# The transposing transfers of an FFN tile's rows: from SP's queue to ACT's

## The chip, the cores and the metric

The kernel runs on one core of a Trainium2 chip. The metric is the device time of one execution in microseconds; several executions are timed and the median is taken. One execution was profiled, and all rows below are from it. TensorE is called PE in the rows, VectorE DVE, ScalarE ACT, GpSimd POOL and SyncE SP; an engine's name with a q is its sequencer, which issues DMAs among other things.

## The reference

A macaron block on x of 4 x 2048 tokens by 256: half a mixture-of-experts FFN, local and global attention, and half the FFN again, with the same weights.

```python
x = x + 0.5 * ffn(layernorm(x), Wr, W1, W2)
x = x + attention(layernorm(x), Wqkv, bqkv, Wout, bout, Wg, bg)
x = x + 0.5 * ffn(layernorm(x), Wr, W1, W2)

# ffn: 8 experts, each token goes to its best 2, an expert takes at most cap tokens
probs = softmax(xf @ Wr)
topk_probs, topk_experts = top_k(probs, 2)
for e in range(8):
    vals, idx = top_k(where(token has e, its gate, -inf), cap)
    y = y.at[idx].add(gate[:, None] * (relu(xf[idx] @ W1[e]) @ W2[e]))
```

## The kernel before

The program is a row of phases: a router, the first FFN, the projection to queries, keys and values, the attention, a second router and the second FFN. The change lies in `ffn_phase` (L911), which is built twice, once for each FFN.

The router has written lists of (token, gate, scale, shift), one list for each expert. The FFN takes them in tiles of 256 entries (two halves of 128 rows), all of one expert. 64 tiles are always there; up to 7 more run if they are in use, and in the profiled execution 4 of them do, so that each FFN runs 68 tiles, 136 in all. Each engine has its own loop over tiles (`tile_loop`, L954); the second FFN has tiles 0 and 1 written out ahead of the loop. Everything is double-buffered by the tile's parity b.

One tile n goes this way:

- SP loads its list into `wanted` (three tiles ahead) and once more into `entry` (for the scatter at the end).
- DVE makes row numbers of it (`sources`, L1179), POOL gathers the rows of x with an indirect DMA for each half (`gather`, L1041).
- ACT normalises the gathered rows with the list's scale and shift (`normalise`, L1146).
- DVE splits them into a high and a low fp16 part (`split_tokens`, L1186).
- Two transposing DMAs, one for each half, turn the parts into `xT` (`turn_tokens`, L998). SP issues them.
- TensorE does the first product in 48 matmuls (L1105), in four pairs of 128 hidden columns, then ACT applies Relu to each pair (L1159) and DVE takes the low part of it (L1197).
- TensorE does the second product in 48 matmuls (L1119); ACT scales it by the gate into `y` (L1168), and POOL scatters `y` with an accumulating DMA for each half (L1060).

Rows are prepared two tiles ahead: while TensorE works on tile n, ACT normalises the rows of tile n+2 between its first Relus, DVE splits them after its four low parts, and the transfers of tile n+2 are issued. SP's order in one tile is: read two list positions, load `entry` of tile n when the scatter of tile n-2 has landed, load `wanted` of tile n+3 when tile n+1 has been normalised, then wait for the split of tile n+2 and for TensorE's first half of tile n (which reads the buffer that the transfers overwrite), and issue the transfers. ACT's order in one tile is: Relu, normalise half 0, Relu, normalise half 1, Relu, Relu, then wait for TensorE's second half, scale.

Ahead of the loop, SP loads the lists of tiles 0 and 1, in the second FFN also the ends of all eight lists (`load_tails`, L975), then issues the transfers of tile 0, loads the list of tile 2, and issues the transfers of tile 1. In the second FFN it then waits until DVE has replaced unused entries in the list ends, which needs a count that TensorE makes after the first half of tile 0, stores the eight list ends again (L1035), waits until they have landed, and enters the loop. ACT, ahead of the loop, normalises the four halves of tiles 0 and 1. TensorE passes the time until the first tile with 32 matmuls whose result isn't used (`stir`, L1136).

No other part of the kernel uses transposing DMAs. ACT's queue is also used for a few loads ahead of the attention (L1673) and of the second router (L271).

Of the kernel before, what the change touches and what calls it, by code (L numbers as in the profile page):

```python
# [9 lines left out]
P = 128  # L10
# [900 lines left out]
def ffn_phase(nc, ctx, c, scratch, which, x_src, acc_d):  # L911
# [5 lines left out]
    two = range(2)  # L917
    PAIRS_F = KF // 2
# [5 lines left out]
    parts = [m.sb(f"parts{b}", [P, HALVES, 2, D], FP16) for b in two]  # L924
    xT = [m.sb(f"xT{b}", [P, 2, KD, SLOTS], FP16) for b in two]
# [5 lines left out]
    def both(name):  # L931
        return [m.sem(f"{name}{b}") for b in two]

    wanted_in, source_ready, normal = both("wanted_in"), both("source_ready"), both("normal")
    entry_in, high_ready, split, turned = both("entry_in"), both("high_ready"), both("split"), both("turned")
    summed, y_ready = both("summed"), both("y_ready")
    x_in, added = c[f"x_in{which}"], c[f"added{which}"]
    hidden = [m.sem(f"hidden{f}") for f in range(PAIRS_F)]
# [15 lines left out]
    def tile_loop(eng, body, between=None):  # L954


        peeled = 0 if spare_rows else 1
        for n in range(2 * peeled):
            body(n, n // 2, n % 2)
        with eng.Fori(peeled, FULL_TILES // 2) as i:  # L960
            for b in two:
                body(2 * i + b, i, b)
        if between is not None:
            between()
        with ExitStack() as nested:
            for n in range(FULL_TILES, TILES):
                used = eng.value_load(c["in_use"][0:1, n:n + 1], min_val=0, max_val=1)
                nested.enter_context(eng.If(used > 0))
                body(n, n // 2, n % 2)
# [5 lines left out]
    def load_tails(eng, experts):  # L975
        rows = {}
        for e in experts:
            rows[e] = tail_rows(eng, e)
            eng.dma_start(tail[:, e, :, :], rows[e]).then_inc(tail_in, 16)
        return rows  # L980

    def follows(n, by):

        return not isinstance(n, int) or n + by < TILES

    with nc.Block() as block:
        @block.sync
        def _(sp):
            def first_entry(n):
                return sp.value_load(c["start_of"][0:1, bass.ds(n, 1)], min_val=0, max_val=LIST_PAD)  # L990

            def load_entries(dst, n, done, start=None):
                if start is None:
                    start = first_entry(n)
                sp.dma_start(dst[:, :, :],
                             list_d[bass.ds(start, SLOTS), :].rearrange("(h p) e -> p h e", p=P)).then_inc(done, 16)

            def turn_tokens(i, b, n):  # L998
                sp.wait_ge(split[b], i + 1)
                sp.nop(nofuse=True)  # L1000
                if n is not None:
                    sp.wait_ge(hidden[PAIRS_F - 1], n + 1)
                sp.nop(nofuse=True)
                for h in two:
                    sp.dma_start_transpose(
                        xT[b][:, :, :, h * P:(h + 1) * P].rearrange("p a k n -> p (a k) n"),
                        parts[b][:, h, :, :].rearrange("p a d -> p (a d)")).then_inc(turned[b], 16)

            def tile(n, i, b):
                start = first_entry(n)  # L1010
                if follows(n, 3):
                    later = first_entry(n + 3)
                for h in two:
                    sp.wait_ge(added[b][h], 16 * i)
                sp.nop(nofuse=True)
                load_entries(entry[b], n, entry_in[b], start)
                if follows(n, 3):
                    sp.wait_ge(normal[1 - b], i + b + 1)
                    sp.nop(nofuse=True)
                    load_entries(wanted[1 - b], n + 3, wanted_in[1 - b], later)  # L1020
                if follows(n, 2):
                    turn_tokens(i + 1, b, n)

            for b in two:
                load_entries(wanted[b], b, wanted_in[b])
            if not spare_rows:
                rows = load_tails(sp, range(EXPERTS))
            turn_tokens(0, 0, None)
            load_entries(wanted[0], 2, wanted_in[0])
            turn_tokens(0, 1, None)  # L1030
            if not spare_rows:
                sp.wait_ge(tail_ready, 1)
                sp.wait_ge(wanted_in[0], 32)
                for e in range(EXPERTS):
                    sp.dma_start(rows[e], tail[:, e, :, :]).then_inc(tail_out, 16)  # L1035
                sp.wait_ge(tail_out, 16 * EXPERTS)
            tile_loop(sp, tile)

        @block.gpsimd
# [103 lines left out]

        @block.scalar
        def _(act):
            def normalise(i, b, h):  # L1146
                if h == 0:
                    act.wait_ge(wanted_in[b], 16 * i + 16)
                act.wait_ge(x_in[b][h], 16 * i + 16)
                ins = act.activation(x[b][:, h, :], x[b][:, h, :], ACT.Identity,  # L1150
                                     scale=wanted[b][:, h, 2:3].bitcast(FP32),
                                     bias=wanted[b][:, h, 3:4].bitcast(FP32))
                if h == 1:
                    ins.then_inc(normal[b], 1)

            def tile(n, i, b):
                for f2 in range(PAIRS_F):
                    act.wait_ge(hidden[f2], n + 1)
                    act.activation(hT[b][0][:, 2 * f2:2 * f2 + 2, :].rearrange("p f n -> p (f n)"),  # L1159
                                   psH[f2][:, :], ACT.Relu).then_inc(h_hi[f2], 1)  # L1160
                    if f2 < 2 and follows(n, 2):
                        normalise(i + 1, b, f2)
                act.wait_ge(summed[b], i + 1)
                act.wait_ge(entry_in[b], 16 * i + 16)
                for h in two:
                    act.wait_ge(added[b][h], 16 * i)
                for h in two:
                    ins = act.activation(y[b][:, h, :], psY[b][:, h * D:(h + 1) * D], ACT.Copy,  # L1168
                                         scale=entry[b][:, h, 1:2].bitcast(FP32))
                ins.then_inc(y_ready[b], 1)  # L1170

            for b in two:
                for h in two:
                    normalise(0, b, h)
            tile_loop(act, tile)

        @block.vector
# [945 lines left out]
```

## Time and profile before

| what | us |
|---|---|
| median of 3 runs | 2917.14 (2916.94 to 2918.19) |
| the profiled execution, its own time | 2916.47 |
| its span, first to last instruction | 2914.7 |
| TensorE busy with matmuls | 2530.3 (87% of the span) |
| ACT busy | 1606.0 (55%) |
| first FFN, first to last matmul of L1105 and L1119 | about 221 to 937 |
| second FFN, the same | about 2174 to 2901 |

The profiled execution is 0.67 us below the median, and its own time is 1.8 us longer than its span. DMA issues are not counted as an engine's busy time; they stand in the rows of its sequencer (SPq, ACTq). A row of the timeline shows start, duration, engine, line, operation and tiles; what stands in brackets is how long the engine sat idle before, and what ended that.

### The profile page before, as it was taken

Reading aid. Unit: us, or ns where it says so; the run is one execution under the profiler, and the core shown is the slowest. Engines: PE = TensorE matmul, PEld = TensorE weight load, DVE = VectorE, ACT = ScalarE, POOL = GpSimd, SP = SyncE. Lnnn points to the kernel's source line nnn. Section 1 sums busy time; section 2 is a strip of 40 time slices with the busy share of each in tenths; the row PEclk is TensorE's granted clock in tenths of the full one; section 3 lists DMA queues with packets and bytes.
Section 4 is the critical chain, followed back from the end, with each engine's and each line's share of the span. In section 5 each row is a group of like instructions: output and inputs, shape, how many; then the busy total and the mean of one; then the engine's idle time right before and its main releaser. Section 6 shows DMA issues by size and latency. Waiting matters only on the chain. (4 is left out here: it accounts for less than half of the span.)

```text
span 2914.7 us, 86760 instructions
## 1 busy us (share of the span) xinstructions
PE 2530.3 (87%) x26651; PEld 2158.5 (74%) x26652; DVE 1711.4 (59%) x4734; ACT 1606.0 (55%) x3519; POOL 1692.5 (58%) x1906
## 2 busy tenths in 40 slices
PE   5549999999998685888888888868848999999998
PEld 4438888888887353777777777756637888888887
DVE  6763333333333585899999999957843333333333
ACT  6733333333343463888889888857723444434433
POOL 5754444444554343688888888845744555544454
PEclk7659999999999898899999999989969999999999
DMA  8524444444444587344444444425514444444444
GB/s 251 187 85 73 76 76 76 76 76 76 75 75 74 148 209 161 88 96 92 102 93 98 96 94 109 94 72 197 183 49 67 76 76 75 76 76 76 75 76 71
DMA packets 583407, 291.64 MB, mean 100 GB/s; under 512 B 404600, under 2 KB 560890, under 8 KB 583036
## 3 DMA queue, kind: packets, MB, share of 16 engines
q1 hardware_dynamic: 518712, 216.33, 30.7%
q0 software_dynamic: 60992, 73.45, 16.8%
q8 instruction: 47, 0.77, 0.1%
q10 hardware_dynamic: 3588, 0.53, 0.1%
q14 instruction: 68, 0.56, 0.1%
HBM read 162.84 MB, written 98.97 MB: 90 GB/s over the span
## 5 line engine op out<-in xcount | busy, mean ns | idle before, releaser
L1197 DVE SCALAR_TENSOR_TENSOR ffn_hT<-ffn_psH,ffn_hT 128x512 f16<-128x512 f32 x544 | 375.8, 691 | 886.1 <-ACT ffn_hT L1159 886.1
L1105 PE MATMUL ffn_psH<-ffn_xT,const_w 128*128 128x256 f16 x6528 | 740.2, 274 | 10.2 <-DMA ffn_xT<-ffn_parts 10.2
L1119 PE MATMUL ffn_psY<-const_w,ffn_hT 128*128 x6528 | 737.6, 273 | 8.3 <-DVE ffn_hT L1197 8.3
L1105 PEld LDWEIGHTS ffn_psH<-ffn_xT,const_w 128*128 x6528 | 641.0, 98 | 88.0 <-issue 11.2
L1119 PEld LDWEIGHTS ffn_psY<-const_w,ffn_hT 128*128 128x128 f16 x6528 | 639.4, 98 | 84.4 <-issue 9.6
L1168 ACT ACTIVATE ffn_y<-ffn_psY,ffn_entry 128x256 f32<-128x256 f32 x272 | 114.0, 470 | 651.6 <-PE ffn_psY L1119 637.9
L1159 ACT ACTIVATE ffn_hT<-ffn_psH 128x512 f16<-128x512 f32 x544 | 324.3, 597 | 219.7 <-PE ffn_psH L1105 215.3
L1925 ACT ACTIVATE att_prob<-att_psS,att_shift 128x192 f32<-128x192 f32 x1024 | 346.7, 421 | 82.8 <-DVE att_probG L1989 80.9
L1711 POOL TENSOR_TENSOR att_probT<-att_prob,att_probT 128x512 f16<-128x512 f32 x320 | 370.6, 1158 | 25.6
L417 POOL DMA_INDIRECT scratch_list<-route_entry,route_slot_i x256 | 246.7, 963 | 158.7 <-issue 93.8
L1861 PE MATMUL att_psT<-const_ident,att_prob 128*128 128x128 f32 x1536 | 265.6, 287 | 45.8 <-DVE att_probT L1996 41.6
L1046 POOL DMA_INDIRECT ffn_x<-scratch_x,ffn_source x142 | 141.4, 996 | 266.9 <-DVE ffn_source L1183 228.3
L1046 POOL DMA_INDIRECT ffn_x<-in_L_attn_hidden_states,ffn_source x142 | 141.3, 995 | 258.9 <-DVE ffn_source L1183 220.4
L1060 POOL DMA_INDIRECT out<-ffn_y,ffn_entry x136 | 218.7, 1608 | 120.4 <-ACT ffn_y L1168 89.5
L1060 POOL DMA_INDIRECT scratch_acc<-ffn_y,ffn_entry x136 | 218.6, 1608 | 120.1 <-ACT ffn_y L1168 88.6
L1708 POOL CAST att_probT<-att_prob 128x512 f16<-128x512 f32 x320 | 194.9, 609 | 125.9 <-ACT att_prob L1916 125.9
L1974 DVE TENSOR_REDUCE att_shift<-att_psS 128x4 f32<-128x768 f32 x256 | 245.2, 958 | 21.6 <-PE att_psS L1846 13.8
L1861 PEld LDWEIGHTS att_psT<-const_ident,att_prob 128*128 128x128 f32 x1536 | 166.6, 141 | 88.5 <-DVE att_probT L1996 69.7
L1150 ACT ACTIVATE ffn_x<-ffn_x,ffn_wanted 128x256 f32<-128x256 f32 x280 | 165.3, 590 | 73.8 <-DMA ffn_x<-scratch_x,ffn_source 39.2
L1916 ACT ACTIVATE att_prob<-att_psT 128x512 f32<-128x512 f32 x320 | 187.8, 614 | 8.1 <-PE att_psT L1862 7.8
L1844 PE MATMUL att_psS<-att_k,att_q 128*128 128x192 f16 x1024 | 180.9, 249 | 0.0
L1840 PE MATMUL att_psS<-const_mask,const_ident 128*128 128x256 bf16 x512 | 142.4, 278 | 40.6 <-DMA att_q<-scratch_qs 28.4
(199 smaller groups left out, 4115.9 us busy)
## 6 DMA issues: line engine op xcount, KB each, us to landing
att_k<-scratch_ks SPq DMA_DIRECT2D x192, 96.0 KB
route_w<-in_L_ffn_W SPq DMA_DIRECT2D x16, 1024.0 KB, 6.0
att_v<-scratch_vs SPq DMA_DIRECT2D x32, 408.0 KB, 3.3
scratch_vs<-qkv_vrow SPq DMA_DIRECT2D x16, 544.0 KB, 4.7
att_v<-scratch_vs SPq DMA_DIRECT2D x32, 272.0 KB, 3.8
att_v<-scratch_vs SPq DMA_DIRECT2D x64, 136.0 KB, 3.6
route_x<-in_L_attn_hidden_states SPq DMA_DIRECT2D x16, 512.0 KB, 7.6
scratch_acc<-in_L_attn_hidden_states SPq DMA_DIRECT2D x16, 512.0 KB, 9.1
```

Of the source, the lines that this page charges most:

```text
L417: pool.indirect_dma_start(out=list_d[:, :], out_offset=bass.IndirectOffsetOnAxis(ap=slot_i[b][:, k, j:j + 1], axis=0), in_=entry[b][:, k, ...
L1046: pool.indirect_dma_start(out=x[b][:, h, :], out_offset=None, in_=x_src[:, :], in_offset=bass.IndirectOffsetOnAxis(ap=source[b][:, h:h + 1 ...
L1060: pool.indirect_dma_start(out=acc_d[:, :], in_=y[b][:, h, :], in_offset=None, compute_op=ALU.add, out_offset=bass.IndirectOffsetOnAxis(ap= ...
L1105: ins = pe.matmul(psH[f2][:, f * SLOTS:(f + 1) * SLOTS], w1[:, wh, k * FFN + col:k * FFN + col + P], xT[b][:, xh, k, :], start=(k == 0 and ...
L1119: ins = pe.matmul(psY[b][:, h * D:(h + 1) * D], hT[b][hh][:, f, h * P:(h + 1) * P], w2[:, wh, f * D:(f + 1) * D], start=(f == 0 and (wh, h ...
L1159: act.activation(hT[b][0][:, 2 * f2:2 * f2 + 2, :].rearrange("p f n -> p (f n)"), psH[f2][:, :], ACT.Relu).then_inc(h_hi[f2], 1)
L1197: dve.scalar_tensor_tensor(hT[b][1][:, 2 * f2:2 * f2 + 2, :].rearrange("p f n -> p (f n)"), psH[f2][:, :], 0.0, hT[b][0][:, 2 * f2:2 * f2 ...
L1708: pool.tensor_copy(probT[s % 4][0][:, :, :].rearrange("p k n -> p (k n)"), prob32[b][:, :]).then_inc(p_hi, 1)
L1711: pool.tensor_tensor(probT[s % 4][1][:, :, :].rearrange("p k n -> p (k n)"), prob32[b][:, :], probT[s % 4][0][:, :, :].rearrange("p k n -> ...
L1861: pe.transpose(psT[b][:, n, :], prob[s % 4][:, n * P:(n + 1) * P], c["ident"][:, :])
L1925: ins = act.activation(prob[bank][:, u * LOCAL:(u + 1) * LOCAL], psS[:, bank, u * LOCAL:(u + 1) * LOCAL], ACT.Exp, bias=shift[s // 2 % 2][ ...
L1974: dve.tensor_reduce(shift[s // 2 % 2][:, :, :], psS[:, first:first + 2, 0:GLOBAL].rearrange("p w (u n) -> p w u n", u=2), AX.X, ALU.max, n ...
```

## The change

The function that waits for a tile's split and issues its two transposing DMAs moves from SP's program to ACT's. On ACT it stands behind the four Relus of a tile and ahead of the wait for TensorE's second half; the explicit wait for TensorE's first half goes, since ACT's fourth Relu waits for the same semaphore. Ahead of the loop, ACT issues the transfers of tiles 0 and 1 after all four normalisations. SP, ahead of the loop, waits for the first normalisation before it loads the list of tile 2, and no longer stands behind transfers there.

```diff
@@ SP @@
-            def turn_tokens(i, b, n):
-                sp.wait_ge(split[b], i + 1)
-                sp.nop(nofuse=True)
-                if n is not None:
-                    sp.wait_ge(hidden[PAIRS_F - 1], n + 1)
-                sp.nop(nofuse=True)
-                for h in two:
-                    sp.dma_start_transpose(
-                        xT[b][:, :, :, h * P:(h + 1) * P].rearrange("p a k n -> p (a k) n"),
-                        parts[b][:, h, :, :].rearrange("p a d -> p (a d)")).then_inc(turned[b], 16)
...
                     load_entries(wanted[1 - b], n + 3, wanted_in[1 - b], later)
-                if follows(n, 2):
-                    turn_tokens(i + 1, b, n)
...
-            turn_tokens(0, 0, None)
+            sp.wait_ge(normal[0], 1)
             load_entries(wanted[0], 2, wanted_in[0])
-            turn_tokens(0, 1, None)
@@ ACT @@
+            def turn_tokens(i, b):
+                act.wait_ge(split[b], i + 1)
+                act.nop(nofuse=True)
+                for h in two:
+                    act.dma_start_transpose(
+                        xT[b][:, :, :, h * P:(h + 1) * P].rearrange("p a k n -> p (a k) n"),
+                        parts[b][:, h, :, :].rearrange("p a d -> p (a d)")).then_inc(turned[b], 16)
...
                     if f2 < 2 and follows(n, 2):
                         normalise(i + 1, b, f2)
+                if follows(n, 2):
+                    turn_tokens(i + 1, b)
                 act.wait_ge(summed[b], i + 1)
...
             for b in two:
                 for h in two:
                     normalise(0, b, h)
+            for b in two:
+                turn_tokens(0, b)
             tile_loop(act, tile)
```

## Rows read from the trace of the kernel before

**Rows 1.** The page, busy time of each engine over the span.
```profile
PE 2530.3 (87%) x26651; PEld 2158.5 (74%) x26652; DVE 1711.4 (59%) x4734; ACT 1606.0 (55%) x3519; POOL 1692.5 (58%) x1906
```

**Rows 2.** Stretches: start:end, length, busy time by engine, granted clock, DMA share, GB/s.
```profile
511.91:522.39 10.48, 10.48 (x99) 9.39 (x97) 3.87 (x8) 4.20 (x8) 5.44 (x5) 1.00 0.50 78
...
255.00:926.00 671.00, 671.00 (x6149) 601.38 (x6148) 247.69 (x448) 268.61 (x512) 333.28 (x256) 1.00 0.49 76
...
2209.00:2890.00 681.00, 681.00 (x6241) 610.35 (x6239) 251.53 (x455) 272.95 (x520) 337.79 (x259) 1.00 0.47 76
```

**Rows 3.** The tile xT: durations ns min/median/max; who waited for it (us, times).
```profile
L1005 SPq DMA_TRANSPOSE ffn_xT<-ffn_parts x280: 1195/1247/1337, 216.9 to 2899.4; - x140
...
  PE ffn_psH L1105: 10.2, 2
```

**Rows 4.** Timeline of one steady tile of the first FFN.
```profile
512.01 5.40 PE L1119 MATMUL ffn_psY<-const_w,ffn_hT 128*128 x48
512.22 0.60 ACT L1159 ACTIVATE ffn_hT<-ffn_psH 128x512 f16<-128x512 f32 x1 [0.71 <-PE ffn_psH L1105]
...
513.90 0.69 DVE L1191 TENSOR_TENSOR ffn_parts<-ffn_x,ffn_parts 128x512 f16<-128x512 f32 x1
...
514.79 2.50 SPq L1005 DMA_TRANSPOSE ffn_xT<-ffn_parts  x2
...
517.46 0.84 ACT L1168 ACTIVATE ffn_y<-ffn_psY,ffn_entry 128x256 f32<-128x256 f32 x2 [4.64 <-PE ffn_psY L1119]
```

**Rows 5.** Timeline of the start of the first FFN.
```profile
216.87 2.63 SPq L1005 DMA_TRANSPOSE ffn_xT<-ffn_parts  x2
217.50 0.60 ACT L1150 ACTIVATE ffn_x<-ffn_x,ffn_wanted 128x256 f32<-128x256 f32 x1 [0.63 <-DMA ffn_x<-in_L_attn_hidden_states,ffn_source]
...
220.87 8.15 PE L1105 MATMUL ffn_psH<-ffn_xT,const_w 128*128 128x256 f16 x48 [3.69 <-DMA ffn_xT<-ffn_parts]
...
223.16 0.95 POOL L1046 DMA_INDIRECT ffn_x<-in_L_attn_hidden_states,ffn_source  x1 [7.46 <-DVE ffn_source L1183]
...
227.35 0.60 ACT L1150 ACTIVATE ffn_x<-ffn_x,ffn_wanted 128x256 f32<-128x256 f32 x1 [3.11 <-DMA ffn_x<-in_L_attn_hidden_states,ffn_source]
...
228.86 5.60 PE L1119 MATMUL ffn_psY<-const_w,ffn_hT 128*128 x48
```

**Rows 6.** Timeline of the start of the second FFN.
```profile
2161.17 8.30 SPq L979 DMA_DIRECT2D ffn_tail<-scratch_list  x8
...
2166.83 0.69 DVE L1191 TENSOR_TENSOR ffn_parts<-ffn_x,ffn_parts 128x512 f16<-128x512 f32 x1
...
2168.24 0.60 ACT L1150 ACTIVATE ffn_x<-ffn_x,ffn_wanted 128x256 f32<-128x256 f32 x1 [0.73 <-DMA ffn_x<-scratch_x,ffn_source]
...
2169.57 2.63 SPq L1005 DMA_TRANSPOSE ffn_xT<-ffn_parts  x2
...
2173.57 8.02 PE L1105 MATMUL ffn_psH<-ffn_xT,const_w 128*128 128x256 f16 x48 [6.54 <-DMA ffn_xT<-ffn_parts]
...
2183.69 4.01 SPq L1035 DMA_DIRECT2D scratch_list<-ffn_tail  x8
2184.03 0.69 DVE L1191 TENSOR_TENSOR ffn_parts<-ffn_x,ffn_parts 128x512 f16<-128x512 f32 x1
...
2195.90 0.84 ACT L1168 ACTIVATE ffn_y<-ffn_psY,ffn_entry 128x256 f32<-128x256 f32 x2 [13.68 <-DMA ffn_entry<-scratch_list]
...
2198.18 1.44 PE L1119 MATMUL ffn_psY<-const_w,ffn_hT 128*128 x6 [5.31 <-DVE ffn_hT L1197]
```

**Rows 7.** Line 271, issued from ACT and from SP: durations ns min/median/max, first and last start.
```profile
L271 ACTq DMA_DIRECT2D route_wout<-in_L_attn_Wout x8: 357/444/908, 1939.8 to 1943.6; - x8
L271 SPq DMA_DIRECT2D route_wout<-in_L_attn_Wout x8: 419/448/737, 1941.6 to 1945.4; - x8
```

**Rows 8.** Timeline of the last tile of the second FFN.
```profile
2898.14 2.51 SPq L1005 DMA_TRANSPOSE ffn_xT<-ffn_parts  x2
...
2900.87 0.84 ACT L1168 ACTIVATE ffn_y<-ffn_psY,ffn_entry 128x256 f32<-128x256 f32 x2 [4.64 <-PE ffn_psY L1119]
```

## The prediction

> **What bounds the kernel now.** I read four views in this order. The page's busy line [rows 1] has TensorE at 87% of the span; where it is not busy is what matters, so the second view is the table of stretches [rows 2]. In the inner part of each FFN, TensorE is busy for 671.00 of 671.00 us and 681.00 of 681.00 us at the granted clock 1.00, the 2.4 GHz level. One tile there takes 10.48 us, and in it ACT is busy 4.20 us. So nothing that moves within a tile of the steady loop can shorten it; it can only lengthen it, if ACT becomes late enough. Third, the view of the tile `xT` [rows 3]: 280 transposing transfers, a median of 1247 ns each on SP's queue, and in the whole program TensorE waited only twice for one, 10.2 us in all. Those two waits are the first tile of each FFN. Fourth, the timelines of a steady tile [rows 4], of the two starts [rows 5, 6] and of the last tile [rows 8].
>
> **The steady loop: 132 tiles (the 136 less the first two of each FFN).** Removed from SP: two transfers a tile, 2.50 us of issue. Added to ACT: the same two, behind the fourth Relu and before the scaling into `y`. ACT's Relu ends at 512.22 + 0.60 = 512.82, the scaling starts at 517.46: ACT is idle 4.64 us, waiting for TensorE's second half. The new wait (for the split) ends when DVE's subtraction does, 513.90 + 0.69 = 514.59; SP issued 0.20 us later, at 514.79, and was through at 517.29 [rows 4]. ACT at the same price is through at 517.29 as well, 0.17 us before the scaling could start. What is queued behind the new wait on ACT is that scaling, the scatter on POOL that reads `y`, and the next tile's four Relus and two normalisations.
>
> How much lateness does it bear? Going round ACT's own loop: from the end of the fourth Relu to the end of the transfers 517.29 - 512.82 = 4.47 us, then ACT's 4.20 us of work up to the next fourth Relu: 8.67 us against TensorE's 10.48. So 1.81 us are spare, 0.90 for each transfer; TensorE hides the whole move as long as a transfer issues in under about 2.15 us on ACT. If that cover were gone, every excess would be paid twice per tile. **Term: 0.**
>
> The price on ACT is the unknown, since no row has this operation there. The nearest row is the one line that the kernel issues in equal halves from both queues: eight loads each, median 444 ns on ACT and 448 on SP [rows 7]. I take SP's 1.25 us. From below it could be shorter, which gains nothing, since the loop isn't bound there; from above I have no row, and a transfer slower than 2.15 us is a rival.
>
> SP's queue, past which the transfers are moved, keeps the two list loads of a tile. They come earlier now, since SP no longer stands at the split; who reads them (ACT's scaling, DVE's sources) is not waiting for them in the steady tile, so this gains 0. POOL's gathers wait for DVE and its scatters for `y`: unmoved.
>
> **The start of the first FFN: later.** SP, which there waits for the split alone, issued tile 0's transfers at 216.87. ACT gets to them only after all four normalisations; the last one runs from 217.50 to 218.10 [rows 5]. If ACT issues a tenth after that one has ended: 218.2 - 216.87 = +1.3 us; if its sequencer runs ahead while the engine is still computing, 217.5 - 216.87 = +0.6. I take +1.3, the dearer end, as no row shows ACT issuing a DMA while it computes. TensorE waits for exactly this (3.69 us before 220.87, [rows 5]), so it is on the path. Tile 1's transfers follow on ACT for 2.5 us and end before the first Relu. Against this: the list for tile 2 was loaded by SP behind tile 0's transfers, its gather was issued at 223.16, ACT normalised the gathered rows only at 227.35, with its second Relu queued behind, and TensorE's second half took 5.60 us instead of 5.40 [rows 4, 5]. Now SP waits only for the first two normalisations, done before 217.50, so the load and the gather come some 3 us earlier, and this goes: between 0 and -0.2, I take -0.2.
>
> After TensorE's idleness the first half of tile 0 runs slower than a steady one: 8.15 us behind a wait of 3.69 us, 8.02 behind 6.54 us in the second FFN [rows 5, 6]. The new waits lie between the two, so I count nothing for it (bounds ±0.1).
>
> **The start of the second FFN: earlier.** Here SP was late: it issued eight loads of list ends until 2169.47 and only then, at 2169.57, tile 0's transfers, though the split had ended at 2166.83 + 0.69 = 2167.52. ACT's last normalisation ends at 2168.84, so ACT issues a tenth later, at about 2168.93: -0.64 us (-1.3 if the sequencer runs ahead from 2168.24) [rows 6]. TensorE waited 6.54 us for this. Does the gain survive? What ends last next is tile 0's scaling: it waits 13.68 us, until 2195.90, for a list load that stands behind the rewriting of the list ends (eight stores from 2183.69), which needs DVE's result after TensorE's first half. Each step hangs on the one before, so all shift by 0.64.
>
> Beside that chain something new happens: ACT issues tile 2's transfers as soon as their split ends, 2184.03 + 0.69 = 2184.72, in the midst of SP's eight stores (2183.69 to 2187.70). Before, they came after. Cost from below 0, from above 2.5 us if the stores wait for the whole issue, and 3.9 with the 1.37 us from issue to landing that the first tile shows (2173.57 - 2172.20). The nearest rows are the two halves of [rows 7], issued at the same time on two queues at equal prices: I take 0.
> On this the Trainium skill (Perfetto Trace Analysis, DMA Instruction — HWDGE) has a rule that speaks against the change: the block that generates descriptors is shared, and is locked for one instruction at a time. By it the stores would stand behind ACT's transfers, and the sum would be near +3.0 instead of +0.5; no row of before has a transposing transfer beside another queue's issue, so the trace neither bears it out nor refutes it.
>
> **The end of each FFN.** The last transfers start at 2898.14; at 2.51 us they are through at 2900.65, the scaling starts at 2900.87 [rows 8]. Term: 0.
>
> **Sum:** +1.3 - 0.2 - 0.64 + 0 = +0.46 us. The profiled execution took 2916.47 us (span 2914.7, 1.8 around it), 0.67 under the median of 2917.14. On the median: 2917.6.
>
> **The rivals.**
> *The two queues hinder each other* where the list ends are rewritten: +2.5 to +3.9 on top, 2920.1 to 2921.5. For it: these stores lie on the path, and a transfer's issue is three times as long as a load's [rows 3, 7]. Against it: the equal prices of two queues at once [rows 7]. Still below 0.2%.
> *ACT becomes the bound (slower).* A transfer takes over 2.15 us on ACT. Then each tile of the loop costs twice the excess, over 132 tiles: 5.8 us more from 2.17 us apiece on; at double SP's price, 2.5 us, (8.67 + 2.50 - 10.48) x 132 = +91 us, 3008. For it: no row has the operation on ACT. Against it: the equal prices in [rows 7], and the 0.90 us of cover per transfer.
> *The freed SP is worth more (faster).* Lists and gathers come earlier and TensorE's waits at the starts go: 3.69 + 6.54 + 5.31 = 15.5 us at most [rows 5, 6], 2902. Against it: the first wait hung on the split already, the second can lose 2169.57 - 2167.52 = 2.05 us at best, and the third hangs on the stores, which the diff leaves where they are.
> That the diff moves nothing on TensorE's path is what I forecast for 132 tiles anyway.
>
> **How the numbers follow.** A measurement of this kernel can tell about 0.2%, 5.8 us, from no change. Forecast 0.79 (own range 2915.6 to 2919.0: the unknowns -0.9 to +0.7 about the median, and beyond them what the runs shown lie off it, 0.2 below and 1.05 above, a little rounded up); the queues hinder each other 0.14; ACT the bound 0.05; faster 0.02. The range 2915.4 to 2920.8 takes in the forecast and most of the first rival. Faster by over 0.2%: 0.02; within: 0.93; slower: 0.05.
>
> **What would show it.** Right: in the inner stretches TensorE is still busy all the time at clock 1.00 and a tile takes 10.48 us; the transfers stand on ACT's queue at some 1.25 us; ACT's wait before the scaling shrinks from 4.64 us to the wait for the split plus next to nothing; TensorE's first wait is some 5.0 us in the first FFN and 5.9 in the second. The first rival would show in the eight stores taking over 6 us instead of 4.01. Wrong: transfers above 2.15 us on ACT, or TensorE idle between tiles.

## The result and the profile after

The changed kernel takes 2913.26 us (median of 20 runs, 2911.03 to 2917.46) against 2917.49 of the kernel before (20 runs, 2916.03 to 2921.02): ratio 0.9985, interval 0.9978 to 0.9991, a gain of 4.2 us (2.6 to 6.4). The median lies within 0.2% of no change, and below the range of the prediction, whose low end is 2915.4. The profiled execution took 2915.29 us, with a span of 2913.5.

The page's busy line hardly differs from [rows 1]. TensorE's sum is 4.0 us smaller with as many instructions, but second profiles of the two kernels have 2527.2 and 2524.7: one profile's sum differs from the next by almost as much, and nothing is read from it.

```profile
PE 2526.3 (87%) x26651; PEld 2155.6 (74%) x26652; DVE 1711.7 (59%) x4734; ACT 1608.3 (55%) x3519; POOL 1695.4 (58%) x1906
```

The stretches of the steady loop, as in [rows 2] (start:end, length, busy time by engine, granted clock, DMA share, GB/s):

```profile
511.64:522.12 10.48, 10.48 (x99) 9.39 (x97) 3.87 (x8) 4.20 (x8) 5.44 (x5) 1.00 0.53 81
255.00:925.00 670.00, 670.00 (x6140) 600.48 (x6138) 247.62 (x448) 269.08 (x512) 332.81 (x256) 1.00 0.48 76
2208.00:2889.00 681.00, 681.00 (x6241) 610.36 (x6239) 251.50 (x455) 273.22 (x520) 338.14 (x259) 1.00 0.47 76
```

A tile still takes 10.48 us, with TensorE busy throughout at clock 1.00. The gain is not here. The tile `xT`, as in [rows 3] (durations in ns, then who waited for it):

```profile
L1136 ACTq DMA_TRANSPOSE ffn_xT<-ffn_parts x280: 1206/1289/1331, 217.9 to 2898.1; - x140
...
  DMA ffn_xT<-ffn_parts: 10.2, 2
```

On ACT a transfer issues in 1289 ns, 42 more than on SP. TensorE still waits for only two of 140 pairs. The steady tile, beside [rows 4]:

```profile
511.74 5.40 PE L1105 MATMUL ffn_psY<-const_w,ffn_hT 128*128 x48
511.94 0.60 ACT L1153 ACTIVATE ffn_hT<-ffn_psH 128x512 f16<-128x512 f32 x1 [0.71 <-PE ffn_psH L1091]
...
513.63 0.69 DVE L1189 TENSOR_TENSOR ffn_parts<-ffn_x,ffn_parts 128x512 f16<-128x512 f32 x1
...
514.40 2.53 ACTq L1136 DMA_TRANSPOSE ffn_xT<-ffn_parts  x2
...
517.18 0.84 ACT L1164 ACTIVATE ffn_y<-ffn_psY,ffn_entry 128x256 f32<-128x256 f32 x2 [4.64 <-issue]
```

The split ends at 513.63 + 0.69 = 514.32, the transfers are through at 516.93, and the scaling starts at 517.18, after the same 4.64 us of idleness as before (issuing a DMA counts as idle here, so the shorter wait that the prediction named can't be seen in this row). The move lies in that idle time, 0.25 us short of its end. The last tile, beside [rows 8], is unchanged too: the transfers end at 2899.37, the scaling starts at 2899.62.

```profile
2896.84 2.53 ACTq L1136 DMA_TRANSPOSE ffn_xT<-ffn_parts  x2
...
2899.62 0.84 ACT L1164 ACTIVATE ffn_y<-ffn_psY,ffn_entry 128x256 f32<-128x256 f32 x2 [4.64 <-PE ffn_psY L1105]
```

What differs is the starts. Timeline of the start of the first FFN, beside [rows 5]:

```profile
217.82 0.60 ACT L1144 ACTIVATE ffn_x<-ffn_x,ffn_wanted 128x256 f32<-128x256 f32 x1 [0.65 <-DMA ffn_x<-in_L_attn_hidden_states,ffn_source]
217.87 5.31 ACTq L1136 DMA_TRANSPOSE ffn_xT<-ffn_parts  x4
...
221.87 7.08 PE L1091 MATMUL ffn_psH<-ffn_xT,const_w 128*128 128x256 f16 x48 [5.14 <-DMA ffn_xT<-ffn_parts]
```

and of the second, beside [rows 6]:

```profile
2170.22 0.60 ACT L1144 ACTIVATE ffn_x<-ffn_x,ffn_wanted 128x256 f32<-128x256 f32 x1 [0.55 <-DMA ffn_x<-scratch_x,ffn_source]
2170.27 5.24 ACTq L1136 DMA_TRANSPOSE ffn_xT<-ffn_parts  x4
...
2174.21 7.08 PE L1091 MATMUL ffn_psH<-ffn_xT,const_w 128*128 128x256 f16 x48 [5.08 <-DMA ffn_xT<-ffn_parts]
...
2183.39 4.43 SPq L1021 DMA_DIRECT2D scratch_list<-ffn_tail  x8
...
2184.49 2.53 ACTq L1136 DMA_TRANSPOSE ffn_xT<-ffn_parts  x2
...
2194.95 0.84 ACT L1164 ACTIVATE ffn_y<-ffn_psY,ffn_entry 128x256 f32<-128x256 f32 x2 [13.03 <-DMA ffn_entry<-scratch_list]
```

In both, ACT's queue issues the first transfer 0.05 us after the last normalisation has begun, not after its end.

Absolute times shift with the phases ahead, so I measure each FFN from its first idle matmul. Two profiles of each kernel, in us; "half" runs from tile 0's first matmul to the matmul after its first product, "stores" is the start of the eight stores, "last" the end of the FFN's last matmul:

| | issue | tile 0 | half | stores | tile 2 | last |
|---|---|---|---|---|---|---|
| first FFN, before | 9.42, 9.40 | 13.42, 13.39 | 7.99, 7.67 | | 37.33, 37.01 | 729.16, 728.85 |
| first FFN, after | 10.15, 10.06 | 14.15, 14.31 | 6.91, 7.90 | | 36.78, 37.93 | 728.62, 729.77 |
| second FFN, before | 11.47, 11.45 | 15.47, 15.44 | 7.85, 8.11 | 25.59, 25.82 | 50.89, 51.15 | 742.73, 742.98 |
| second FFN, after | 10.16, 10.13 | 14.10, 14.06 | 6.91, 6.91 | 23.28, 23.24 | 47.64, 47.16 | 739.47, 739.00 |

The second FFN is shorter by 742.86 - 739.24 = 3.6 us on average, all of it ahead of tile 2 (51.02 - 47.40 = 3.6). The first comes to +0.2 on average, less than its two profiles of one kernel differ. The phases in between, which the change doesn't touch, took 1219.6 to 1224.2 us in these profiles and in those of the experiments below but `x7` (from the first FFN's last matmul to the second's first idle one), so a span alone can't show 4 us, and the table can.

### The profile page after: what moved, and what is told of

Its sections match the earlier page's. It is cut to its first block and busy times, and to the rows that moved or that the text cites. A ratio compares the mean times of both kernels' runs of the same rounds, so it can differ in the third digit from the quotient of the medians.

```text
span 2913.5 us, 86561 instructions
## 1 busy us (share of the span) xinstructions
PE 2526.3 (87%) x26651; PEld 2155.6 (74%) x26652; DVE 1711.7 (59%) x4734; ACT 1608.3 (55%) x3519; POOL 1695.4 (58%) x1906
```

## The experiments

Each ratio is to the kernel before, run in turn with it on the same chip.

| kernel | us | before | ratio, interval | first FFN | second FFN |
|---|---|---|---|---|---|
| x1_start_only | 2912.74 | 2916.61 | 0.9989, 0.9980 to 0.9998 | 728.65 | 739.17 |
| x2_loop_only | 2915.53 | 2916.61 | 1.0001, 0.9992 to 1.0010 | 729.22 | 742.09 |
| x3_wait_norm | 2915.60 | 2916.61 | 0.9997, 0.9988 to 1.0006 | 729.34 | 741.68 |
| x4_turn_between | 2912.97 | 2916.61 | 0.9986, 0.9977 to 0.9995 | 728.89 | 739.13 |
| x5_after_stir | 2914.04 | 2915.88 | 0.9988, 0.9979 to 0.9997 | 727.79 | 741.32 |
| x6_before_stir | 2916.53 | 2915.88 | 0.9999, 0.9990 to 1.0008 | 728.69 | 742.82 |
| x7_twice | 3029.32 | 2915.88 | 1.0383, 1.0364 to 1.0402 | | |
| x8_between_stir | 2916.28 | 2915.88 | 0.9998, 0.9989 to 1.0007 | 728.89 | 741.38 |
| x10_after_full | 2909.88 | 2915.55 | 0.9979, 0.9970 to 0.9988 | 727.15 | 738.66 |
| x11_before_full | 2914.85 | 2915.55 | 0.9995, 0.9986 to 1.0004 | 730.04 | 742.23 |
| y1_tails_split | 2915.05 | 2916.45 | 0.9996, 0.9987 to 1.0005 | 728.81 | 739.31 |
| y2_tails_split_full | 2906.87 | 2916.45 | 0.9967, 0.9955 to 0.9979 | 726.81 | 736.17 |

The FFN columns are from one profile of each kernel. How far that one speaks for the median: in `x1` to `x4` the two FFNs together are 4.0, 0.6, 0.8 and 3.8 us shorter than in the kernel before (the mean of its two profiles), and the medians of the totals 3.9, 1.1, 1.0 and 3.6 us. In `y1` it is 3.7 against 1.4, in `x6` and `x8` 0.4 and 1.6 shorter against 0.7 and 0.4 longer.

**The two halves of the change.** `x1` moves only the four transfers ahead of each loop to ACT, with SP's new order there; `x2` moves only those inside the loop. ACT's function is that of the change.

```diff
@@ x1: ACT, ahead of the loop; SP keeps its own in the loop @@
+            for b in two:
+                turn_tokens(0, b)
@@ SP @@
-            turn_tokens(0, 0, None)
+            sp.wait_ge(normal[0], 1)
             load_entries(wanted[0], 2, wanted_in[0])
-            turn_tokens(0, 1, None)
...
+            for b in two:
+                sp.wait_ge(turned[b], 32)
             tile_loop(sp, tile)
@@ x2: SP @@
-                if follows(n, 2):
-                    turn_tokens(i + 1, b, n)
@@ x2: ACT @@
+                if follows(n, 2):
+                    turn_tokens(i + 1, b)
                 act.wait_ge(summed[b], i + 1)
...
+            for b in two:
+                act.wait_ge(turned[b], 32)
             tile_loop(act, tile)
```

> Only the transfers of tiles 0 and 1 go to ACT; the loop's stay on SP, which waits before its loop until the first four have landed. Theory S (the gain of 4.2 us is made in the two starts): 3 to 4.5 us below the kernel before; from the first stir matmul to TensorE's first matmul of tile 0, 14.1 us in both FFNs (before: 13.42 and 15.47; the changed kernel: 14.15 and 14.10). Rival L (the gain is made in the loop, by SP's freed queue): within 1 us of the kernel before.

> The mirror: tiles 0 and 1 stay with SP as before, the loop's transfers go to ACT. Theory S: the starts are those of the kernel before (13.4 and 15.5 us from the first stir matmul to tile 0); from there to tile 2 in the second FFN up to 1.0 us shorter, since SP no longer stands at transfers between its list loads; total 0 to 1.3 us below before. Rival L: 3 to 4.5 us below before. In both the steady tile is 10.48 us.

Moving 272 transfers in the loop gives 1.0001; moving the 8 ahead of the loops gives 0.9989, and its second FFN takes 739.17 us like that of the whole change, against 742.09 in `x2`. The intervals overlap a little (0.9992 to 0.9998), but medians and profiles say the same: the gain sits in the first transfers.

**When ACT's queue issues.** `x3` makes ACT's queue wait for ACT's own last normalisation, which is what the prediction assumed it would do anyway. `x4` goes the other way and puts tile 0's transfers ahead of tile 1's normalisations.

```diff
@@ x3: after, ACT @@
+            act.wait_ge(normal[1], 1)
             for b in two:
                 turn_tokens(0, b)
@@ x4: after, ACT @@
             for b in two:
                 for h in two:
                     normalise(0, b, h)
-            for b in two:
                 turn_tokens(0, b)
```

> The changed kernel, with one wait more: ahead of its first transfers ACT waits until its own last normalisation has ended. Theory Q (ACT's queue issues a DMA while the engine still computes; the issue was seen 0.05 us after that normalisation began): the first transfer is issued 0.6 us later, some 10.75 us after the first stir matmul in both FFNs (changed kernel: 10.15 and 10.16), and each start is up to 0.6 us longer, the total up to 1.2 us more. Rival (the queue waits for the engine anyway, and the rows' starts mislead): unchanged.

> The changed kernel, with ACT's order ahead of the loop as normalise tile 0, transfers of tile 0, normalise tile 1, transfers of tile 1. Theory S: the first transfer goes right behind the split, some 9.4 us after the first stir matmul in both FFNs, 0.7 and 0.8 us ahead of the changed kernel, and each start is shorter by that: 1.5 us less in total than the changed kernel, 5.5 to 6 less than before, give or take what the clock does. Rival: ACT stands at the split and the issue, tile 1's normalisation comes some 4 us later, and what tile 0 gains tile 1 loses: not below the changed kernel.

Start of the second FFN in `x3`, timeline:

```profile
2167.99 0.60 ACT L1144 ACTIVATE ffn_x<-ffn_x,ffn_wanted 128x256 f32<-128x256 f32 x1 [0.61 <-DMA ffn_x<-scratch_x,ffn_source]
...
2168.68 5.24 ACTq L1136 DMA_TRANSPOSE ffn_xT<-ffn_parts  x4
...
2172.93 8.10 PE L1091 MATMUL ffn_psH<-ffn_xT,const_w 128*128 128x256 f16 x48 [6.25 <-DMA ffn_xT<-ffn_parts]
```

With the wait, the issue stands 0.69 us behind the normalisation's start instead of 0.05. In the second FFN that is 0.62 us (10.78 against 10.16), yet tile 0 comes 0.93 later, its half takes 7.93 us instead of 6.91, and tile 2 starts at 49.83 instead of 47.64: 0.6 us of issue has become 2.2, of which 0.3 is a longer way from the issue to the first matmul (4.25 against 3.94 us) and 1.0 the half. The median is 2915.60, against 2912.74 of `x1` and 2912.97 of `x4` beside it, so most of the gain hangs on that 0.6 us; the interval (from 0.9988) just touches that of the change (up to 0.9991).

`x4` brings tile 0's issue 0.7 and 0.6 us further ahead (9.44 and 9.53), and gains no more than the change; 5.5 to 6 us had been expected. In the first FFN the gather of tile 2 is too late for it; its rows, normalised in the line below, hold up the Relu behind them and TensorE's second half (6.20 us from its first matmul to the next product's, instead of 5.24):

```profile
228.26 0.60 ACT L1144 ACTIVATE ffn_x<-ffn_x,ffn_wanted 128x256 f32<-128x256 f32 x1 [1.15 <-DMA ffn_x<-in_L_attn_hidden_states,ffn_source]
```

**The margin of the loop.** `x7` issues every transfer twice, the second time into a tile that nothing reads, so that ACT's queue carries four a tile.

```diff
@@ x7: after, ACT @@
-                for h in two:
+                for dst, h in ((xT, 0), (again, 0), (xT, 1), (again, 1)):
                     act.dma_start_transpose(
-                        xT[b][:, :, :, h * P:(h + 1) * P].rearrange("p a k n -> p (a k) n"),
+                        dst[b][:, :, :, h * P:(h + 1) * P].rearrange("p a k n -> p (a k) n"),
```

> The changed kernel with every transposing transfer issued twice on ACT, the second time into a tile that nothing reads. ACT then issues 5.06 us per tile. By the prediction's round of ACT's loop (8.67 us with 2.50 of issue, 1.81 spare) a steady tile takes 11.2 us instead of 10.48, TensorE is idle 0.7 us in each, and the total is some 95 us above the changed kernel. Rival (ACT's issue does not hold its compute up): 10.48 us, the total within 3 us of the changed kernel.

Timeline and stretch of one tile of `x7`:

```profile
507.79 5.40 PE L1092 MATMUL ffn_psH<-ffn_xT,const_w 128*128 128x256 f16 x48
508.00 1.30 ACTq L1137 DMA_TRANSPOSE ffn_xT<-ffn_parts  x1
...
509.33 1.31 ACTq L1137 DMA_TRANSPOSE ffn_again<-ffn_parts  x1
510.84 0.84 ACT L1165 ACTIVATE ffn_y<-ffn_psY,ffn_entry 128x256 f32<-128x256 f32 x2 [7.45 <-issue]
```

```profile
507.79:519.02 11.23, 10.89 (x98) 9.18 (x96) 3.93 (x7) 3.76 (x8) 5.21 (x5) 1.00 0.55 94
```

Now the scaling starts only when the fourth transfer is out (509.33 + 1.31 = 510.64), ACT has been idle 7.45 us, and the tile takes 11.23 us. 132 tiles by 0.75 are 99 of the 113 us. Of the remaining 14, 6.5 are tile 0, which waits for all four of its transfers and starts at 18.62 and 16.77 us instead of 13.42 and 15.47; the rest is not followed. With enough issue on its queue ACT does become the bound, and the change stands 0.9 us a transfer away from it.

**The clock, or the issue?** One could hold that a chance difference of TensorE's clock made the difference and the order of the queues nothing. Three kernels fill TensorE's idle time ahead of tile 0 with more idle matmuls, and `x9` profiles the kernel before and the changed one once more, one run each (2915.64 and 2913.16; their profiles are the second numbers of the first table).

```diff
@@ x5: after; x6: before (46); x8: x4 with 50, and this order on DVE @@
-STIR_FIRST, STIR, STIR_FFN = 12, 8, 32
+STIR_FIRST, STIR, STIR_FFN = 12, 8, 50
@@ x8: DVE @@
             split_tokens(0, 0)
-            split_tokens(0, 1)
             sources(1, 0)
+            split_tokens(0, 1)
```

> The changed kernel with 50 instead of 32 unused matmuls ahead of tile 0 in each FFN, so that TensorE idles about 1.3 us instead of 5.1 before it. Theory K (what the trace shows: tile 0's first half runs at the granted clock 0.50 for part of its time after an idle stretch): the half takes 5.24 us in both FFNs instead of 6.91, 3.3 us less in total than the changed kernel, 7 to 8 us less than before. Rival (the half is slow for another reason, late weights or PSUM): still 6.9 us, the total unchanged.

> The kernel before with 46 instead of 32 unused matmuls, so that TensorE idles some 0.7 us ahead of tile 0 in the first FFN and 3.6 in the second. Theory K: 5.24 us instead of 7.99 for the half in the first FFN, between 5.24 and 7.9 in the second; total 2.7 to 5.4 us less than before. If the whole gain of the change were a matter of the clock (rival C), this kernel and the previous one, both at the full clock, would be level within 1 us; by theory S the previous one stays some 2 us ahead, nearly all of it in the second FFN (its transfers 1.3 us earlier, its list loads up to 1 us shorter, the first FFN 0.7 us longer).

> ACT issues tile 0's transfers right behind its split, ahead of tile 1's normalisation; DVE computes tile 2's row numbers ahead of tile 1's split, so that tile 2's gather does not wait behind it; and 50 unused matmuls keep TensorE busy ahead of tile 0. Theory S with K: against the changed kernel the first transfer 0.7 us earlier in each FFN, the first half 5.24 instead of 6.91 us, no stall in the second half of tile 0 in the first FFN (5.24 us): 4.5 us less than the changed kernel, 8 to 9 less than before. Rival: what ends last next (tile 2's gather, the list ends) takes the gain back: no better than the previous kernel with 50 unused matmuls.

> The changed kernel once more, for one more profile. Theory P (how long the granted clock stays at 0.50 around tile 0 goes with the kernel, as in the nine profiles so far): tile 0's first half takes 6.9 us in both FFNs, and the two FFNs, from the first stir matmul to the first load of the next phase and to the last scatter, take 1486.0 us together. Rival (it is drawn anew in each execution): the half may as well take 7.7 to 8.1 us in either.

> The kernel before once more. Theory P: 7.7 to 8.1 us for tile 0's first half in both FFNs, 1489.8 us for the two FFNs together. Rival: 6.9 us may as well be seen.

The stretches around tile 0 of the second FFN in `x9_before_again` (granted clock is the third number from the end):

```profile
2166.50:2171.50 5.00, 0.00 (x0) 0.00 (x0) 1.12 (x2) 0.60 (x2) 0.00 (x0) 1.00 0.30 47
2172.00:2178.00 6.00, 5.52 (x27) 3.94 (x28) 3.98 (x16) 0.68 (x2) 2.01 (x2) 0.50 0.33 70
2178.50:2180.50 2.00, 2.00 (x21) 1.79 (x20) 2.00 (x6) 1.58 (x4) 0.00 (x0) 1.00 0.04 8
```

and in the changed kernel:

```profile
2169.50:2174.00 4.50, 0.00 (x0) 0.00 (x0) 1.12 (x2) 0.77 (x2) 0.00 (x0) 1.00 0.46 70
2174.50:2177.50 3.00, 3.00 (x16) 2.06 (x14) 2.93 (x13) 0.60 (x1) 1.78 (x2) 0.50 0.41 83
2178.00:2181.00 3.00, 3.00 (x30) 2.70 (x28) 3.00 (x10) 2.26 (x4) 0.00 (x0) 1.00 0.17 49
```

Both have a stretch at 0.50, the 1.2 GHz level, after TensorE stood idle. In the kernel before it is 6.8 us long, in the changed one, where TensorE came back sooner, 3.4. Tile 0's half follows its start in nine profiles with 32 idle matmuls: started at 13.4 to 14.1 us in the second FFN it took 6.8 to 6.9 us (after twice, `x1`, `x4`, `y1`), at 15.0 to 15.9 it took 7.7 to 8.1 (before twice, `x2`, `x3`). In `x7`, which starts at 16.77 us, it took 7.25, so later is not always longer. In the first FFN there is no such order, and theory P of `x9` missed there: the changed kernel took 6.91 us in one profile and 7.90 in the other. `y1`, which leaves the first FFN as in the kernel before, took 6.63 us there against 7.99 and 7.67, and the shortest idleness of all (3.59 us, `x2`) had the longest half (8.06). So in the first FFN the length is drawn anew in each execution. In the second the idle matmuls ahead took 8.8 to 9.2 us in all these profiles, in the first 8.4 to 9.8; that this makes the second one regular is a guess that no run tests.

In all three filled kernels the half falls to 5.2 or 5.9 us, and none gains on the kernel that it was built from, where about 3 to 5 us had been expected. `x5` does gain in the first FFN (727.79) and loses it in the second (741.32). In `x6` TensorE is through with the half sooner, and then waits 2.04 us in the second half for what hangs on the gather of tile 2; its Relu stands behind the normalisation of those rows:

```profile
226.96 0.60 ACT L1150 ACTIVATE ffn_x<-ffn_x,ffn_wanted 128x256 f32<-128x256 f32 x1 [3.95 <-DMA ffn_x<-in_L_attn_hidden_states,ffn_source]
...
229.00 0.82 PE L1119 MATMUL ffn_psY<-const_w,ffn_hT 128*128 x6 [2.04 <-DVE ffn_hT L1197]
```

In `x5` tile 0 of the second FFN is no longer slow. But tile 1, which waits for the lists behind the rewritten list ends, stands in a stretch at 0.50 in every kernel with 32 idle matmuls, and in `x5` this stretch is longer. The changed kernel, then `x5`:

```profile
2195.00:2205.00 10.00, 5.05 (x24) 3.19 (x25) 3.94 (x8) 3.93 (x8) 5.28 (x5) 0.50 0.35 54
```

```profile
2191.00:2204.50 13.50, 7.17 (x34) 4.77 (x35) 3.95 (x8) 3.98 (x8) 7.01 (x6) 0.50 0.47 51
```

So `x10` and `x11` fill that wait as well, in both kernels alike, with idle matmuls in a PSUM bank of their own.

```diff
@@ x10: after (53 in both FFNs); x11: before (50 and 59) @@
-                    pe.matmul(psH[0][:, :], c["w1"][:, 0, 0, 0:P], c["w1"][:, 0, 0, 0:2 * SLOTS], start=True, stop=True)
+                    pe.matmul(psD[:, :], c["w1"][:, 0, 0, 0:P], c["w1"][:, 0, 0, 0:2 * SLOTS], start=True, stop=True)
...
+                        if not spare_rows and isinstance(n, int) and n == 1 and h == 0 and f in (0, 2):
+                            stir(18 if f == 0 else 10)
...
-            stir(STIR_FFN)
+            stir(53 if spare_rows else 53)
```

> The changed kernel with unused matmuls, in a PSUM bank of their own, wherever TensorE idles in the two starts: 53 instead of 32 ahead of tile 0, and in tile 1 of the second FFN 18 and 10 at its two waits for the hidden activations. The granted clock should stay at 1.00 from there on, tile 0's half at 5.24 us in both FFNs, and the second half of tile 1 near 5.3 us plus its waits: some 5 us less than the changed kernel, 9 less than before. Rival (what the earlier kernels with 46 and 50 unused matmuls showed: the low stretch only moves): not below the changed kernel.

> The kernel before with the same filling (50 and 59 ahead of tile 0, the same 18 and 10). Both now run at the full clock, so the difference to x10_after_full is the change without the clock. Theory S with Q: the first FFN 0.5 to 0.7 us shorter here than there, the second 2.0 to 2.4 us longer, 1.4 to 1.9 us in total behind. Rival C (the clock is no part of the gain): 4 us behind, as the unfilled pair.

Tile 0's half and the stores in the second FFN, `x10` and then `x11` (timelines):

```profile
2173.10 5.41 PE L1092 MATMUL ffn_psH<-ffn_xT,const_w 128*128 128x256 f16 x48 [0.59 <-DMA ffn_xT<-ffn_parts]
...
2181.73 4.98 SPq L1022 DMA_DIRECT2D scratch_list<-ffn_tail  x8
```

```profile
2173.33 5.41 PE L1106 MATMUL ffn_psH<-ffn_xT,const_w 128*128 128x256 f16 x48 [0.68 <-DMA ffn_xT<-ffn_parts]
...
2183.05 4.98 SPq L1036 DMA_DIRECT2D scratch_list<-ffn_tail  x8
```

With tile 0's half at 5.25 us in both, the changed queues are still 2914.85 - 2909.88 = 5.0 us ahead. In the second FFN, counted from its first idle matmul, tile 0 starts 1.38 us earlier (14.08 against 15.46) and the stores 2.47 (22.71 against 25.18). A chance difference of the clock in tile 0 is out as the whole cause. But the expectation for `x11`, 1.4 to 1.9 us behind, missed, and 5.0 is nearer to the 4 us that the rival with no part for the clock had named: this pair does not confirm that the clock was part of the gain. Nor is it clean behind the stores. In the first FFN of `x11` tile 0's second half waited for the late gather and took 9.04 us; in the second one TensorE waited again in tile 1 (1.77 and 0.60 us) and ran there at 0.50 for some 3 us, so that of the 3.6 us between the second FFNs (742.23 - 738.66) the 2.47 up to the stores are the part that the clock doesn't touch. `x10` itself stays short of the 9 us that had been expected, at 5.7 under before, and its interval overlaps that of the changed kernel.

**Must it be ACT?** SP was late in the second FFN because eight loads stood ahead of its transfers. `y1` leaves the transfers on SP and gives four of those loads to ACT. `y2` adds to it SP's order of the changed kernel (the list of tile 2 first) and the filling.

```diff
@@ y1: before, SP @@
-                rows = load_tails(sp, range(EXPERTS))
+                rows = load_tails(sp, range(EXPERTS // 2))
...
+                for e in range(EXPERTS // 2, EXPERTS):
+                    rows[e] = tail_rows(sp, e)
                 sp.wait_ge(tail_ready, 1)
@@ y1: ACT, ahead of its normalisations @@
+            if not spare_rows:
+                load_tails(act, range(EXPERTS // 2, EXPERTS))
@@ y2: y1, SP; idle matmuls as in x10, 51 in both FFNs @@
-            turn_tokens(0, 0, None)
+            sp.wait_ge(normal[0], 1)
             load_entries(wanted[0], 2, wanted_in[0])
-            turn_tokens(0, 1, None)
+            for b in two:
+                turn_tokens(0, b, None)
```

> The kernel before, all transfers on SP, but four of the eight loads of list ends in the second FFN are issued by ACT, which idles then. Theory S (the gain lies in tile 0's transfers of the second FFN no longer waiting for SP's queue): they go right behind the split, some 9.5 us after the first stir matmul (before: 11.47; changed kernel: 10.16), tile 0 starts at 13.5 instead of 15.47, its half takes 6.9 instead of 7.9, the second FFN is 3 to 4 us shorter, the total 3 to 4.5 us below before: level with the change or better. Rival A (it takes ACT's queue, or SP free in the loop): within 1 us of before.

> y1, with the list of tile 2 loaded ahead of the first transfers as in the change, and unused matmuls in TensorE's waits (51 ahead of tile 0; 18 and 10 in tile 1 of the second FFN). Theory S: first transfers at 9.5 us in both FFNs against 10.1 in x10_after_full, no stall in the second half of tile 0 in the first FFN; 5 to 7 us below before, about 1 us below x10_after_full's distance. Rival A: ACT's queue is worth something of its own, and this stays 2 us or more behind x10_after_full's distance of 5.7 us.

`y1`, timeline of the second start:

```profile
2167.36 0.69 DVE L1195 TENSOR_TENSOR ffn_parts<-ffn_x,ffn_parts 128x512 f16<-128x512 f32 x1
2168.13 2.64 SPq L1005 DMA_TRANSPOSE ffn_xT<-ffn_parts  x2
```

SP now issues 0.08 us after the split has ended (2168.05), and the second FFN takes 739.31 us, as in the changed kernel. By its total, `y1` can't be told from before (-3.8 to +1.5 us, where 3 to 4.5 less had been expected); for its second FFN the single profile speaks, of an execution 1.4 us under `y1`'s median. `y2` (6 runs) is the fastest of all, 0.9967, 9.6 us under before; its interval (0.9955 to 0.9979) lies all but wholly below the changed kernel's (from 0.9978), and both its FFNs are shorter than in every other kernel. Against `x10`, which has ACT's queue and nearly the same filling (53 idle matmuls instead of 51), it is not behind (9.6 us under before against 5.7; the intervals overlap), where the rival that ACT's queue is worth something of its own had it 2 us or more behind. In its second start TensorE has next to no wait for the first tile, and the clock stays at 1.00 (timeline, then stretch):

```profile
2168.72 5.41 PE L1109 MATMUL ffn_psH<-ffn_xT,const_w 128*128 128x256 f16 x48 [0.42 <-DMA ffn_xT<-ffn_parts]
```

```profile
2169.00:2200.00 31.00, 28.36 (x255) 22.08 (x254) 11.36 (x30) 7.67 (x15) 7.70 (x7) 1.00 0.30 50
```

## Why the prediction missed, step by step

- **The loop, term 0: held.** A transfer issues in 1.29 us on ACT, under the 2.15 worked out. `x2` alone gives 1.0001. `x7` puts the excess about where the round of ACT's loop said it would be (11.23 us a tile; 4.47 - 2.50 + 4 x 1.30 + 4.20 = 11.37 by that sum).
- **The starts: the end that was named and not taken.** The prediction had both ends (+1.3 or +0.6 in the first FFN, -0.64 or -1.3 in the second) and took the dearer "as no row shows ACT issuing a DMA while it computes". It does: +0.73 and +0.66 in the first FFN, -1.31 and -1.32 in the second, in two pairs of profiles. `x3` puts the other end back and loses most of the gain. But this step alone is not the miss: with the end that was not taken the sum is +0.6 - 0.2 - 1.3 = -0.9 us, 2916.2, which the range still holds. The stall of 0.2 us in the first FFN went, as expected. TensorE's wait there is 5.14 us, near the 5.0 of the forecast, but by accident: the idle matmuls ahead of it took 9.00 us instead of 9.73, and in the second profile, where they took 8.39, the wait is 5.92. In the second FFN it is 5.08 in both, and not 5.9.
- **The clock after the idleness, "nothing, bounds ±0.1": mis-sized.** The step argued that both new waits lie between the two old ones, whose halves were alike. In the second FFN the half fell from 7.85 and 8.11 to 6.91 us, 0.9 to 1.2. Two alike durations at two waits said nothing of what lies between. That the earlier start is what shortens it rests on the order of nine profiles in the second FFN (6.8 to 6.9 us behind 4.50 to 5.21 us of idleness, 7.7 to 8.1 behind 6.25 to 6.92); `x7` (7.25 behind 7.82) and the first FFN don't keep to it.
- **"Each step hangs on the one before, so all shift by 0.64": wrong behind the stores.** From tile 0's half to the stores it is a pure shift (2.27 us in all four profiles). From the stores to tile 2 it is 25.30 and 25.33 us before, 24.36 and 23.92 after, another 0.9 to 1.4. Of this 0.39 is that SP loads `wanted` 0.63 instead of 1.02 us after `entry`, which `x1`, `x2` and `y1` show too, and for which I have no cause. Most of the rest, 0.3 to 1.2, lies between the stores' start and the load of `entry` behind their landing: 10.25 and 10.14 us before, 9.80 and 9.00 after. It is 9.07 to 9.75 in `x1` to `x4` and `y1`, but 10.86 and 10.85 in `x5` and `x10`, which have the changed queues too; so it can't be tied to the change, and what sets it stays open.
- **The sum, remade.** Second FFN, the means of the two profiles of each kernel: -1.38 (tile 0) - 1.07 (its half) - 1.17 (behind the stores) = -3.62 us; first FFN +0.2, less than two profiles differ. The prediction had -0.64 and +1.1. Its own range has a slip besides: 2917.14 - 0.9 - 0.2 is 2916.0, and 2915.6 follows only with the 0.67 us that the profiled execution lies under the median.
- **The rival that the two queues hinder each other: there, and small.** The eight stores took 4.43 and 4.45 us beside ACT's transfers, 4.01 without them. In the kernels with 32 idle matmuls they took 4.41 to 4.49 wherever ACT's transfers ran beside them (after twice, `x2`, `x3`, `x4`), and 4.0 to 4.19 elsewhere (before twice, `x1`, `y1`). That is 0.4 us where the rival had 2.5 to 3.9. The rule that the prediction weighed (the Trainium skill, Perfetto Trace Analysis, DMA Instruction — HWDGE) agrees with the trace in its sign; by its strict reading the stores would have waited for each transfer's whole issue, and by the trace they didn't. In the kernels with more filling the stores took 4.00 to 5.37 us, above 4.9 both with and without ACT's transfers beside them, so something else lengthens them as well.
- **The rival "the freed SP is worth more", given 0.02:** its direction was right, and the starts were the place, but the three waits that it named hardly fell: 5.14 + 5.08 + 4.67 = 14.9 us after, against 15.5. The gain came from work that starts earlier and runs faster. What stood against it, "the second can lose 2.05 us at best", counted only the issue and left out tile 0's half and what lies behind the stores.

That the change needs no ACT, and that what stands ahead in the queue counts, is what `y2` shows by its total and `y1` by one profile. The Trainium skill (DMA: Bandwidth & Descriptors, Issuing engines are not separate DMA queues) says that starting DMAs from several engines at once only saves the time that the sequencer needs to start them. The trace agrees: with half of the eight loads moved instead of the transfers, tile 0's transfers are issued at 9.44 us in `y1` against 10.16 in the changed kernel, and the second FFN takes 739.31 against 739.47 us.

## What to carry to other kernels

When a transfer changes its queue, look at what stands ahead of it there at the start of a phase, not in the steady loop: 272 moved transfers were worth nothing here, and in the second FFN the first ones, issued 1.3 us earlier, went with 3.6 us, of which some 0.8 can't be tied to them. An earlier or later start behind an idle stretch of TensorE can change the clock of the work behind it, so a price of nothing for that needs a reason. Filling the idleness ahead of tile 0 alone gained nothing (`x5`, `x6`, `x8`). `y2`, which fills tile 1's waits too and has tile 0's transfers right behind the split, gained 9.6 us; how much of it is the filling and how much the inputs that come earlier was not separated.

## What the runs showed of the hardware unexpectedly

ACT's queue issues a DMA while the ACTIVATE ahead of it is still computing, 0.05 us after that began, unless it is made to wait for its end (then 0.69 us). And in the second FFN, behind 1.2 us more idleness on TensorE (6.25 against 5.08), the half tile took 1.0 us longer (7.93 against 6.91), and the stretch at granted clock 0.50 around it was 6.8 instead of 3.4 us long (2171.7 to 2178.5 in `x3`, 2174.3 to 2177.7 in the changed kernel). In the first FFN idleness and half go in no order.
